# Changes of stage in a fused audio tower: leftovers placed later, roots through logarithm and exponential, the last experts' first steps placed sooner

**Profile.** One profiled execution on the slowest core, in us unless ns is written; L12 is line 12 of the kernel. 1 busy time (PEld: TensorE's weight loads), 2 busy tenths in 40 slices (PEclk: granted clock), 3 DMA queues, 4 the chain that ended last, 5 costly groups with the idle time before them and its releaser, 6 DMA issues. The chain is left out here.

```text
span 980.4 us, 35512 instructions
## 1 busy us (share of the span) xinstructions
PE 924.4 (94%) x12674; PEld 670.1 (68%) x12674; DVE 702.7 (72%) x1964; ACT 642.8 (66%) x1205; POOL 518.7 (53%) x814
## 2 busy tenths in 40 slices
PE   7899988999798999999999997899999999969998
PEld 2355556777566888888888884566666666658887
DVE  4577745777666577877878778788888888875553
ACT  1245556888666677877878775777777777754444
POOL 0001015888684578787887875455555656452110
PEclk8899998999999999999999998999999999999999
DMA  8624000000000000000000000000000000000001
GB/s 281 110 34 64 0 2 1 2 0 0 2 1 1 3 3 3 0 0 0 0 0 0 1 3 1 1 3 0 0 0 0 0 0 0 1 2 18 21 21 28
DMA packets 10961, 14.89 MB, mean 15 GB/s; under 512 B 9392, under 2 KB 9520, under 8 KB 9968
## 3 DMA queue, kind: packets, MB, share of 16 engines
q1 hardware_dynamic: 10704, 13.63, 6.1%
q10 hardware_dynamic: 192, 0.39, 0.2%
HBM read 11.92 MB, written 2.10 MB: 14 GB/s over the span
## 5 line engine op out<-in xcount | busy, mean ns | idle before, releaser
L1807 ACT ACTIVATE e_hid<-ps,cst 128x512 f32<-128x512 f32 x256 | 155.1, 687 | 53.7 <-PE ps L1579 53.7
L1514 POOL TENSOR_TENSOR e_acc<-e_acc,e_part 128x512 f32<-128x512 f32 x96 | 122.2, 1273 | 34.1 <-DVE e_part L1735 27.1
L1591 PEld LDWEIGHTS ps<-ew,e_hid 128*64 128x64 f32 x4096 | 124.8, 138 | 21.9 <-issue 10.4
L1591 PE MATMUL ps<-ew,e_hid 128*64 128x64 f32 x4096 | 133.8, 224 | 0.0
L1579 PE MATMUL ps<-e_xs,ew 64*128 64x256 f32 x1024 | 129.7, 393 | 0.0
L1735 DVE TENSOR_TENSOR e_part<-ps,e_wt 128x512 f32<-128x512 f32 x128 | 86.8, 687 | 44.5 <-PE ps L1591 39.6
L1579 PEld LDWEIGHTS ps<-e_xs,ew 64*128 64x128 f32 x1024 | 94.6, 189 | 15.7 <-issue 2.7
L2004 POOL TENSOR_TENSOR a_sum<-a_part 128x256 f32<-128x256 f32 x64 | 46.5, 727 | 94.0 <-DVE a_part L2112 93.9
L2073 PEld LDWEIGHTS ps<-cst,a_ex 128*128 128x128 f32 x512 | 56.6, 143 | 50.7 <-issue 50.7
L2101 DVE TENSOR_REDUCE a_rmax<-ps 128x8 f32<-128x1024 f32 x64 | 78.1, 1221 | 14.9 <-PE ps L2065 13.0
L226 POOL TENSOR_TENSOR t_prob<-t_ex,t_rscale 128x512 f32<-128x512 f32 x8 | 11.9, 1491 | 133.2 <-DVE t_rscale L477 133.2
(11 more groups left out here) (258 smaller groups left out, 1994.0 us busy)
## 6 DMA issues: line engine op xcount, KB each, us to landing
x_in<-x_dram SPq DMA_DIRECT2D x42, 128.0 KB, 4.8
cst<-cst_dram SPq DMA_DIRECT2D x1, 3101.0 KB, 13.0
out_dram<-e_res SPq DMA_DIRECT2D x16, 128.0 KB, 2.0
ew<-ew_dram SPq DMA_DIRECT2D x1, 1024.0 KB, 15.1
cst<-cst_dram SPq DMA_DIRECT2D x1, 704.0 KB, 5.1
ew<-ew_dram SPq DMA_DIRECT2D x1, 512.0 KB, 16.9
x_in<-x_dram ACTq DMA_DIRECT2D x6, 64.0 KB, 3.7
x_in<-x_dram SPq DMA_DIRECT2D x6, 64.0 KB, 3.8
```

What stands on the lines that cost most here:

```text
L1514: eng.tensor_tensor(acc[:, :, :, :], acc[:, :, :, :], part[n % RING][:, :, :, :], ALU.add).then_inc(sum_sb.sem, 1)
L1591: mm = eng.matmul(m.ps[rows, 6 + n % 2, to:to + C], hid[e % 8][:, a:a + C], w2[:, e * C:e * C + C], start=True, stop=True)
L1807: nc.scalar.activation(hid[e % 8][:, :].rearrange("p (r t) -> p r t", r=2), m.ps[:, 4 - 2 * (n % 2):6 - 2 * (n % 2), j * 256:(j + 1) * 256 ...
```

**Timings so far.**

| what | value |
| --- | --- |
| time, median of 3 | 989.29 us (987.90 to 990.42) |
| the profiled execution: its time, its span | 982.16 us, 980.4 us |
| busy PE (matmul) | 924.4 us, 94% of the span |
| busy DVE, ACT, POOL | 702.7, 642.8, 518.7 us (72, 66, 53%) |
| granted TensorE clock, mean | 0.977 of full speed |
| attention of layer 0 begins | about 155 us into the span |
| attention of layer 1, first scores | 595.08 us |
| experts of layer 1, first hidden product | 880.90 us |

**Reference program.**

```python
def norm(x):  m, v = mean(x, -1), var(x, -1); return (x - m) / sqrt(v + 1e-5)

h = tokenizer(x)                                   # 64 samples x 128 tokens x 64 channels
# layer 0
y = h1 + attn0(norm(h1))                           # h1 = norm(h); local and linear attention, 8 heads
y = y + mlp(norm(y))                               # gelu, 256 hidden
t = norm(y)                                        # 16 experts, the best 2 of each token
moe = sum(softmax(top2(t @ gate)) * expert_out(t))
h = h + norm(t + moe) * gamma + beta
# layer 1
q, k, v = heads(norm(h))                           # 8 heads of 64
h = h + softmax(q @ k.T * SCALE) @ v @ Wout + bout
t = norm(h)                                        # 32 experts, the best 1 of each token
h = h + relu(expert[argmax(t @ router)](t))
```

**Patch.**

- The norms n1 (both parts), n2 (first part), n5 (second part), n6 (both) and the last group of experts 0 get 1/sqrt(v + eps) as exp(-0.5 ln(v + eps)) on ScalarE and one refining step of three VectorE operations. The activation table in those stretches is one that holds logarithm and exponential. The other roots stay Sqrt and reciprocal.
- Attention 0: transpose and copy of group 1 come ahead of its first round, the late norm of n1 after the first keys.
- Experts 0 to attention 1: the last group's sums, statistics and variance leave the tail of experts 0 and are done after sample 0 of attention 1; what was done after samples 0, 1, 2 and the first round comes a sample or two later. The mean subtraction on GpSimd moves likewise.
- Attention 1 to experts 1: the variance of n6's first part is taken in the last round but one; the norm, transpose, copy, logits, choice and the transpose of the choice for group 0 of experts 1 come one or two samples sooner, and the group's logits use another bank.

The diff, cut to its core:

```diff
@@ -687,18 +698,48 @@
 
             sl = samples[n]
             eng.wait_ge(var_sb, n + 1)
-            nc.scalar.activation(dev[:, sl], var[:, sl], ACT.Sqrt, bias=m.eps[:, :]).then_inc(std_sb, 1)
+            if n not in logs:
+                nc.scalar.activation(dev[:, sl], var[:, sl], ACT.Sqrt, bias=m.eps[:, :]).then_inc(std_sb, 1)
+                return
+            before = logs.index(n) * per
+            nc.scalar.activation(log[:, sl], var[:, sl], ACT.Ln, bias=m.eps[:, :]).then_inc(log_sb, 1)
             if twice:
-                nc.scalar.activation(dd[:, sl], var[:, sl], ACT.Sqrt, bias=m.eps2[:, :],
-                                     scale=1.0 + EPS).then_inc(std_sb, 1)
+                nc.scalar.activation(log2[:, sl], var[:, sl], ACT.Ln, bias=m.eps2[:, :],
+                                     scale=1.0 + EPS).then_inc(log_sb, 1)
+            eng.wait_ge(log_sb, before + 1)
+            nc.scalar.activation(dev[:, sl], log[:, sl], ACT.Exp, scale=-0.5).then_inc(std_sb, 1)
+            if twice:
+                eng.wait_ge(log_sb, before + 2)
+                nc.scalar.activation(dd[:, sl], log2[:, sl], ACT.Exp, scale=-0.5).then_inc(std_sb, 1)
+
+        def refine(eng, sl, first, v, shift, to, count):
+
+            eng.scalar_tensor_tensor(out=diff[:, sl], in0=first[:, sl], scalar=-0.5, in1=first[:, sl],
+                                     op0=ALU.mult, op1=ALU.mult).then_inc(root_sb, 1)
+            eng.wait_ge(root_sb, count + 1)
+            eng.scalar_tensor_tensor(out=m2[:, sl], in0=v[:, sl], scalar=shift, in1=diff[:, sl],
+                                     op0=ALU.add, op1=ALU.mult).then_inc(root_sb, 1)
+            eng.wait_ge(root_sb, count + 2)
+            eng.scalar_tensor_tensor(out=to[:, sl], in0=m2[:, sl], scalar=1.5, in1=first[:, sl],
+                                     op0=ALU.add, op1=ALU.mult).then_inc(ready, 1)
 
         def inverse(eng, n=0):
             sl = samples[n]
+            if n not in logs:
+                eng.wait_ge(std_sb, per * n + 1)
+                eng.reciprocal(rstd[:, sl], dev[:, sl]).then_inc(ready, 1)
+                return
+            before = logs.index(n) * per
+            if twice:
+                eng.wait_ge(var_sb, n + 1)
+                eng.tensor_scalar(var2[:, sl], var[:, sl], 1.0 + EPS, EPS * EPS, ALU.mult, ALU.add).then_inc(own2, 1)
             eng.wait_ge(std_sb, per * n + 1)
-            eng.reciprocal(rstd[:, sl], dev[:, sl]).then_inc(ready, 1)
+            refine(eng, sl, dev, var, EPS, rstd, 2 * before)
             if twice:
+                eng.wait_ge(ready, value * n + 2)
                 eng.wait_ge(std_sb, per * n + 2)
-                eng.reciprocal(rstd2[:, sl], dd[:, sl]).then_inc(ready, 1)
+                eng.wait_ge(own2, n + 1)
+                refine(eng, sl, dd, var2, 0.0, rstd2, 2 * before + 2)
 
         def dve(eng):
             variance(eng)
...
@@ -1075,7 +1116,7 @@
             mm.then_inc(y_ps.sem, 1)
 
         def rest(g, b, left, back):
-            if left:
+            if left and back:
                 turn(g + 1, 1 - b)
             if back:
                 turn_keys(g - 1, 1 - b)
@@ -1098,6 +1139,7 @@
         eng.wait_ge(m.a0_scaled, 3)
         eng.wait_ge(m.a1_weights_sb, 2)
         features(0, 0)
+        turn(1, 1)
         eng.wait_ge(pre_sb, 5)
         eng.wait_ge(*before)
         tokens(0, 0)
@@ -1203,13 +1245,14 @@
                 count(g - 2, 1)
             if back:
                 out(g - 1)
+            if left == 2 and not back:
+                m.parts["n1"][2](eng, 1)
 
         m.left["tokenizer"]()
         eng.wait_ge(pre_sb, 5)
         tokens(0, 0)
         key_maxima(0)
         query_maxima(0, 0)
-        m.parts["n1"][2](eng, 1)
         lagged(eng, TG, lambda g, b: None, rest)
         count(TG - 1, 0)
         count(TG - 1, 1)
@@ -1284,9 +1327,9 @@
 
         eng.wait_ge(pre_sb, 5)
         features(0)
+        inputs(1, 1)
+        keys(0, 0)
         m.parts["n1"][1](eng, 1)
-        eng.preload_act_table(ACT.Exp)
-        keys(0, 0)
         lagged(eng, TG, lambda g, b: None, rest)
 
     return dict(pool=pool, pe=pe, dve=dve, act=act)
...
@@ -1668,7 +1711,17 @@
 
         def normal(g):
             eng.wait_ge(dev_sb.sem, dev_sb.at(g))
-            eng.reciprocal(y_rstd[:, :], y_dev[:, :]).then_inc(rstd_sb.sem, 1)
+            if isinstance(g, int) and g == TG - 1:
+                eng.scalar_tensor_tensor(out=y_root[:, :], in0=y_dev[:, :], scalar=-0.5, in1=y_dev[:, :],
+                                         op0=ALU.mult, op1=ALU.mult).then_inc(root_last, 1)
+                eng.wait_ge(root_last, 1)
+                eng.scalar_tensor_tensor(out=y_root[:, :], in0=y_var[:, :], scalar=EPS, in1=y_root[:, :],
+                                         op0=ALU.add, op1=ALU.mult).then_inc(root_last, 1)
+                eng.wait_ge(root_last, 2)
+                eng.scalar_tensor_tensor(out=y_rstd[:, :], in0=y_root[:, :], scalar=1.5, in1=y_dev[:, :],
+                                         op0=ALU.add, op1=ALU.mult).then_inc(rstd_sb.sem, 1)
+            else:
+                eng.reciprocal(y_rstd[:, :], y_dev[:, :]).then_inc(rstd_sb.sem, 1)
             eng.wait_ge(yc_sb.sem, yc_sb.at(g))
             eng.wait_ge(rstd_sb.sem, rstd_sb.at(g))
             eng.wait_ge(h_sb.sem, h_sb.at(g - 1))
...
@@ -1769,10 +1822,10 @@
                     if back:
                         normal(g - 1)
 
-        def tail(g, b):
-            sums(g)
-            count_y(g)
-            variance(g)
+        def summed():
+            sums(TG - 1)
+            count_y(TG - 1)
+            variance(TG - 1)
 
         def scaled():
             result(TG - 2)
@@ -1783,11 +1836,11 @@
             result(TG - 1)
             count(TG - 1)
 
-        m.left["dve"] = {0: scaled, 1: last, 2: lambda: m.parts["n5"][0](eng, 1)}
+        m.left["dve"] = {0: summed, 1: scaled, 2: last, 3: lambda: m.parts["n5"][0](eng, 1)}
         best(0)
         choose(0)
         soften(0)
-        rounds(eng, rest, tail)
+        rounds(eng, rest)
 
     def act(eng):
         def exp(g):
@@ -1834,7 +1887,14 @@
                 if e == 15 and back:
                     deviation(g - 1)
 
-        m.left["act"] = lambda: deviation(TG - 1)
+        def last_root():
+            eng.wait_ge(var_sb.sem, var_sb.at(TG - 1))
+            eng.wait_ge(rstd_sb.sem, rstd_sb.at(TG - 2))
+            nc.scalar.activation(y_log[:, :], y_var[:, :], ACT.Ln, bias=m.eps[:, :]).then_inc(log_last, 1)
+            eng.wait_ge(log_last, 1)
+            nc.scalar.activation(y_dev[:, :], y_log[:, :], ACT.Exp, scale=-0.5).then_inc(dev_sb.sem, 1)
+
+        m.left["act"] = last_root
         T.act(eng, 0, 0, hid_ps)
         eng.preload_act_table(ACT.Exp)
         exp(0)
...
@@ -2015,10 +2076,11 @@
             sums = v[b][:, :, 0:H * V].rearrange("p s (h c) -> p s h c", c=V)[:, :, :, C]
             eng.memset(sums, 1.0).then_inc(ones_set, 1)
             eng.memset(v[b][:, :, H * V:], 1.0).then_inc(ones_set, 1)
-        m.left["pool"]()
-        rounds(eng, ("lag2", "x1"), turned, early=1, lag2=lag2,
-               after={"round": lambda: eng.wait_ge(T.norm[0], 4), ("last", 2): lambda: m.early["e1"](eng, 0),
-                      ("last", 3): lambda: m.early["e1"](eng, 1)})
+        after = dict(m.left["pool"])
+        after["second", 2] = lambda: eng.wait_ge(T.norm[0], 4)
+        after["last", 0] = lambda: m.early["e1"](eng, 0)
+        after["last", 1] = lambda: m.early["e1"](eng, 1)
+        rounds(eng, ("lag2", "x1"), turned, early=1, lag2=lag2, after=after)
 
     def piece_pe(eng, g, b, k):
 
@@ -2090,7 +2152,8 @@
                                     v[b][:, s, head * V:head * V + W], start=True, stop=True)
             mm.then_inc(sum_ps.sem, 1)
 
-        after = {"tail": lambda: m.early["e1_turn"](eng), TS: lambda: m.early["e1_logits"](eng)}
+        after = {("last", 1): lambda: m.early["e1_turn"](eng), ("last", 2): lambda: m.early["e1_logits"](eng),
+                 TS: lambda: m.early["e1_turn_hot"](eng)}
         rounds(eng, ("now", "x0", "lag1", "x1", "lag2", "x2"), turned, piece, done=1, after=after,
                now=now, lag1=lag1, lag2=lag2)
 
...
@@ -2116,19 +2179,18 @@
             eng.bn_stats(m.stat[:, sample(g, s), :], m.h[:, sample(g, s), :]).then_inc(h_stat.sem, 1)
 
         after = dict(m.left["dve"])
-        after["round"] = lambda: m.parts["n5"][2](eng, 1)
-
-        def last_round():
-            m.parts["n6"][0](eng, 0)
-            m.early["e1_sel"](eng)
+        after["second", 1] = lambda: m.parts["n5"][2](eng, 1)
+        after["second", 3] = lambda: m.early["e1_sel"](eng)
 
         def last():
             lag3(TG - 1, 1, TS - 1)
             m.parts["n6"][0](eng, 1)
 
-        after["last round"] = last_round
-        after["last", 1] = lambda: m.parts["n6"][2](eng, 0)
-        after[TS] = lambda: m.early["e1_choose"](eng)
+        after["late", 0] = lambda: m.parts["n6"][3](eng, 0)
```

(93 more changed lines are left out.)

19 lines of the change are left out of this document (8 added, 11 removed).

**Estimate beforehand.** TensorE, busy 94% of the span, sets the time. The terms 2 + 3.5 + 3.5 + 1 - 1.5 gave 8.5 us, taken as 8 because some would reappear as another wait: 981.3 us, range 975.5 to 987.

**After the run.** Change in run time: -1.3%.

The changed kernel takes 975.26 us (median of 4 runs, 975.01 to 976.20) against 988.60 us for the kernel before (4 runs, 986.16 to 990.42). The ratio is 0.9871, with a 95% interval of 0.9848 to 0.9893: faster by 1.3%, or 13.3 us where 8 had been predicted. The first median lies 0.2 us under the low end of the predicted range, the second inside it.

The account below looks back on a forecast made before the run.

Parts of the forecast that it names:

- the terms of the clock: Slower TensorE products after waits: 1.1 us at the start of attention 1 and 0.9 us at experts 1.
- the term of experts 1: Start of experts 1: choice taken sooner gives 3 us, plus 0.9 for the clock, less 0.4 for delayed VectorE parts: 3.5 us.
- Attention 0, predicted 2 us: Start of attention 0: of TensorE's 2.68 us wait for group 1's copy, 2 us go; the 1.28 us table load disappears.
- The step that put the late root's activations on ScalarE's path: Attention 0: ScalarE must still do group 0's exponentials and two more short activations before copying group 1's features; 2 us counted.
- Attention 1, predicted 3.5 us: Start of attention 1: 3.1 us of wait plus 1.1 for the clock, less 0.7 for pushed-back VectorE work.
- The 3.1 us in which VectorE came late to the first scores: Attention 1: scores end at 596.10, VectorE's maximum begins at 599.17 behind experts 0's tail; the delay passes to TensorE.
- the strongest rival of the prediction: VectorE paces attention 1's first and last samples, boundaries win nothing, about 4 us of work give 993 us; slower: chance 0.06.
- The step that failed: Experts 1: with the choice taken sooner, about 1.5 of 4.5 us stay for logits and masks, so 3 us go.
- the 4.5 us: Start of experts 1: from the end of attention's last products (877.23) to the hidden product (881.73).
- The 0.9 us for the clock: Experts 1: the first hidden product takes 2.80 us against 1.90 later; 0.9 us counted as gain.
- One microsecond for table loads: Table loads that go inside attention 0 and 1 are mostly hidden; 1 us gained.
- 1.5 against it for the refining steps: Refining steps on VectorE take back 1 to 2 us, entered in the sum as 1.5.

Follow-up runs that it names:

- the second: The median of a second set of runs of the changed kernel, unedited, beside the kernel before: 976.83 against 986.90 us, ratio 0.9895.

**Why the prediction was right, and where its terms were off.**

**The cause.** The change removes stands of TensorE at the start of attention 0 and in attention 1, and a smaller one ahead of experts 0; about half of what it gains, by an estimate, is paid out by the clock. Each of the two larger parts, put alone into the kernel before, makes it faster: attention 0's order with its roots takes 981.5 us and the spread leftovers of experts 0 take 981.0, against 986.6. Each of these times includes the moved reciprocal in the MLP (VectorE's reciprocal for the first group of norm n3, put ahead of the next group's sums and statistics), which takes 1.35 us off TensorE's wait ahead of experts 0. The early steps of experts 1, with the same move, take 984.3 us. Less 1.35 for the move, the parts are 3.8, 4.3 and 1.0 us; with the move once they add up to 10.4 us. The 1.35 is a wait in the traces and was not timed alone. The whole measured 10.1 us in one set of runs (976.8 against 986.9) and 13.3 in the other (975.3 against 988.6). That a forecast of 8 us came so near is partly luck: the terms of the clock were too small and the moved reciprocal was missing, while the term of experts 1 was larger than that part brought alone.

**How the clock pays.** The mean granted clock rose from 0.972 to between 0.979 and 0.9815, in the medians of the timed runs. That is 14 to 19 us less at 1.2 GHz. What that costs is seen within one kernel: the changed one took 975.0 us at 0.982 and 984.4 us at 0.973, with 18 us more at the lower level and TensorE busy 6.2 us longer; the other 3.3 us are longer standing, partly for the input of the tokenizer. That is 0.34 us for each us at the lower level, and a line through all eleven traces of this study (busy time over time at 1.2 GHz) gives 0.39. By these rates 14 to 19 us are worth 5 to 7 of the 10 to 13 us (an estimate; the rest is shorter waiting). The Trainium skill, "TensorE: Matmul & The Clock Gate", section "Terms", puts the penalty at the throttled time times (1 - K/N), which is half at the half rate. By that rule 18 us would cost 9; TensorE's busy time in this pair grew by 6.2. The clearest share is that of attention 1: over the 50 us from its first scores the granted clock is 0.90 in all five traces without the spread leftovers and 0.97 in all six with them, about 7 us less at 1.2 GHz, which by the same rates is 2.4 to 2.7 of the 4.1 us that the stage gained. The prediction counted 1.1 + 0.9 us for the clock. That is the one large term that was too small: it priced the product right behind each wait, and not the stretch that stays at the lower level after it.

**Attention 0, predicted 2 us: right mechanism, too small for the timed runs.** The copy did go ahead of the root, and the table load disappeared. The wait of 2.68 us turned into one of 3.39 us at the local scores, yet the third key and value product came 1.9 us sooner after the stage's first products, and the second one ran at the full clock (0.70 us against 1.22). Alone it measured 5.1 us, 3.8 without the MLP's move, and its trace shows only 1.8 us in this stage; where the rest lies isn't shown. The step that put the late root's activations on ScalarE's path was right, though what waits behind them is the copy of the queries and not that of the features: with Sqrt in that place and its two table switches the wait was 6.00 us, and the kernel took 980.6 us. With the order of before and the new roots it took 982.0. In the traces neither half shortens the stage without the other (93.2 and 93.1 us, against 92.1 before and 90.3 with both). The Trainium skill, "ScalarE: Activation LUTs", section "Table sets: the hidden batching unit", has exponential and logarithm in one set, and exponential and square root in different ones; the traces agree: three loads of 1.28 us around that start with Sqrt, none between logarithm and exponential.

**Attention 1, predicted 3.5 us: right in sum, incomplete in place.** The 3.1 us in which VectorE came late to the first scores did pass on to TensorE, as forecast: the second scores came 3.0 us sooner. But the sums and the variance that had made VectorE late now sit behind sample 0 and hold up the third scores by 2.42 us. That is the strongest rival of the prediction, by which VectorE paces the first samples and nothing is won; it takes back about half, 1.7 us being left at the first attention output. It doesn't give its 993 us, because the leftovers behind it do fit. The other 2 us came from a wait that the prediction didn't name: VectorE had stood 2.69 us on a reciprocal whose root was behind a copy and a table load, and TensorE 2.47 us behind VectorE. With the reciprocal two samples later that wait is 0.85 us, even where Sqrt is kept. The part alone measured 5.7 us, 4.3 without the MLP's move.

**Experts 1, predicted 3.5 us: the wrong gate, and the size stays open.** The step that failed is that the choice was what the 4.5 us waited for. It was one of two gates. With the choice taken sooner, the next group's logits wait 1.83 us for VectorE's last part of attention, and last product to hidden product is 3.9 us instead of 4.5 (at the full clock, in other traces, 3.1 instead of 3.7): 0.6 us where 3 were counted. The 0.9 us for the clock is not the part's to give: the first hidden product took 3.65 us in one trace of the changed kernel and 1.93 in the other, and as short a time with the early steps at their old places. Alone the part measured 2.3 us (0.3 to 4.0) with the MLP's move, so about 1 us. Taken out of the whole it costs 1.1 to 2.6 us between the medians, and 0.2 to 0.5% between the ratios to the kernel before, which is 2.3 to 4.6 us. No trace shows more than the 0.6 us, so where the rest comes from is left open.

**What was missed.** The reciprocal in the MLP isn't in the prediction at all. It took TensorE's wait ahead of experts 0 from 3.15 to 1.80 us in every kernel that has it. Its worth in time, 1.35 us, is that difference and not a run of its own. In six of nine traces that have it experts 0's first hidden product also ran at the full clock (2.00 us), in three it didn't (3.72 to 3.79), and in both traces without it it took over 3.4; so it may be worth more.

**The small terms.** One microsecond for table loads and 1.5 against it for the refining steps were not measured apart. VectorE is busy 5.5 us more and ScalarE 8.2 us less, and neither sets the end in the stages' middles. But the roots' change is not small for its place: with every root back to Sqrt and reciprocal the whole is 0.4 to 0.7% slower, and in its trace 2.9 us of that lie at attention 0 (93.2 us for the stage's main stretch against 90.3).

**What stays open.** Outside attention 1, which of the low stretches appears in which execution. The tokenizer's length differs between traces of kernels that are nearly identical up to there (its last product begins between 152.7 and 158.0 us), partly by a wait for the input of 0 to 5.4 us. So a single trace can't carry a difference of 5 us, and the split of the clock's share over the starts is known from traces only, not from the timed runs.

**What to carry to other kernels.**

At a change of stage, ask for each wait of TensorE what it waits for second: a gate that is removed gives back only the time to the next gate, here 0.6 us of 4.5. Look in the in-order lists of the helping engines for short operations that wait on another engine (a reciprocal behind a root, a root behind a table load) and put bulk work between the two; then price the stretch of lower clock after the stand, not the stand alone. Where order and another form of an operation are changed together, measure each without the other, and by medians.

**What the runs showed of the hardware.**

- One unchanged program ran from 975.0 to 984.4 us, with its mean granted clock between 0.982 and 0.973; over ten sets of runs of nine kernels the median time nearly follows the median clock, from 986.6 us at 0.972 to 975.3 at 0.9815.
- A short wait can be followed by slow products: behind waits of 1.88 to 2.68 us at attention 0 the products of 128x256 took 1.22 us, where those behind no long wait took 0.70. It need not be: behind the same wait of 1.83 us the first hidden product of experts 1 took 3.65 us in one trace of the changed kernel and 1.93 in the other.
- A us at the lower clock level cost 0.34 us of TensorE's busy time between two traces of one program, and 0.39 over eleven traces.
- A table load is paid by engines that load none: a copy of 1.01 us, the load of 1.28 and the root of 0.31 ahead of n5's reciprocal held VectorE for 2.69 us, and TensorE for 2.47. The Trainium skill, "ScalarE: Activation LUTs", section "What ACT_TABLE_LOAD costs", gives 2.66 us for every switch to another set, with a drain beside the load. The rows here don't show one: the load began 0.01 us after the end of the copy and the root 0.01 us after the load, so this switch took ScalarE 1.28 us, and VectorE's 2.69 is near the page's number by chance, made up of the copy, the load and the root.
- Logarithm and exponential on 128x16 elements took 0.31 and 0.21 us, without a load, against 0.31 for the Sqrt behind a load of 1.28.
